# Normalising beside the reads of PSUM, and nine unread products at the start of a fused attention and expert kernel

## What was changed

Three things change. On POOL, the memset of `ones` comes first and has a semaphore; TensorE waits for it and makes nine products of `ones` with itself, 512 columns each, into a PSUM bank, which nothing reads, before it begins with the setup. On POOL in the attention stage, the normalisation of tile i stands in iteration i, behind the pair's small operations and one scatter, with the other scatters behind it; it stood first in iteration i+1. On VectorE, the pair's operations on SBUF (chosen experts, mask, reciprocal square root) all stand ahead of the reciprocal, the maximum and bias of the next tile stand ahead of the rows' arithmetic, and behind the reciprocal come first the operations that read PSUM.

```diff
--- before.py
+++ after.py
@@ -199,7 +199,7 @@
         FA, FB, FO = 0, 2, 4
 
 
-        names = """consts_ready ctx_loaded wk_loaded wq_loaded wv_loaded wo_loaded small_loaded vT_zeroed
+        names = """ones_ready consts_ready ctx_loaded wk_loaded wq_loaded wv_loaded wo_loaded small_loaded vT_zeroed
         setup_done_pe setup_copied setup_hi setup_lo gate_lo gate_c_ready ln1_stats ln1_chain ln1_ve ln1_r0 ln1_act ln1_ready
         xn_ready xT_ready xhi_ready xlo_ready scores_ready max_ready bias_ready gx_ready e_ready rtot_ready
         pr_ready pT_ready pT_copied y_ready x1_ready x1_stored logit_ready st_ready mv_ready ve_ready
@@ -401,9 +401,9 @@
 
         @block.gpsimd
         def _(pool):
+            nc.gpsimd.memset(ones[:, :], 1.0).then_inc(s["ones_ready"], 1)
             nc.gpsimd.memset(ident[:, :], 0.0)
             nc.gpsimd.memset(before[:, :], 1.0)
-            nc.gpsimd.memset(ones[:, :], 1.0)
             nc.gpsimd.memset(head0[:, :], 0.0)
             nc.gpsimd.memset(pad[:, :], 0.0)
             nc.gpsimd.memset(rows[:, :, :, :], 0.0)
@@ -438,20 +438,10 @@
                     rows[:, wp, tile, :], None).then_inc(scattered[wp], 16)
 
             def body(i, q, live, pair, part):
-                if live(-1):
-                    t, sl = i - 1, (q + 1) % 2
-                    pool.wait_ge(s["rtot_ready"], t + 1)
-                    nc.gpsimd.tensor_tensor(
-                        prob[:, sl, 0:HL].rearrange("p (h l) -> p h l", h=H), prob[:, sl, 0:HL].rearrange("p (h l) -> p h l", h=H),
-                        rtot[:, sl, :].unsqueeze(2).to_broadcast([P, H, L]), ALU.mult).then_inc(s["pr_ready"], 1)
                 if pair(4):
                     w, wp = pair(4)
                     pool.wait_ge(s["ve_ready"], w + 1)
                     nc.gpsimd.tensor_tensor(r2[:, wp, :], ve2[:, wp, :], minus_half[:, :], ALU.pow).then_inc(s["r2_ready"], 1)
-                if pair(7):
-                    w, wp = pair(7)
-                    scatter(wp, 1, 0)
-                    scatter(wp, 1, 1)
                 if pair(6):
                     w, wp = pair(6)
                     pool.wait_ge(s["xn2_hi"], w + 1)
@@ -466,12 +456,27 @@
                     pool.wait_ge(s["share_chain"], w * 2 + 2)
                     nc.gpsimd.tensor_tensor(notes(rows[:, wp, :, :], 0), share_ch[:, wp, :, 0, :], share_ch[:, wp, :, 1, :],
                                             ALU.add).then_inc(s["payload_ready"], 1)
+                if pair(7):
+                    w, wp = pair(7)
+                    scatter(wp, 1, 0)
+
+                if live(0):
+                    t, sl = i, q % 2
+                    pool.wait_ge(s["rtot_ready"], t + 1)
+                    nc.gpsimd.tensor_tensor(
+                        prob[:, sl, 0:HL].rearrange("p (h l) -> p h l", h=H), prob[:, sl, 0:HL].rearrange("p (h l) -> p h l", h=H),
+                        rtot[:, sl, :].unsqueeze(2).to_broadcast([P, H, L]), ALU.mult).then_inc(s["pr_ready"], 1)
+                if pair(6):
+                    w, wp = pair(6)
                     pool.wait_ge(s["rows_filled"], w + 1)
                     pool.wait_ge(s["payload_ready"], w + 1)
                     pool.wait_ge(s["rows_ready"], w + 1)
                     pool.sem_inc(s["issued_pool"], 1)
                     scatter(wp, 0, 0)
                     scatter(wp, 0, 1)
+                if pair(7):
+                    w, wp = pair(7)
+                    scatter(wp, 1, 1)
 
             attend(pool, body)
 
@@ -717,6 +722,12 @@
                     v.tensor_tensor(parts(wp)[:, :, D:2 * D], xn2[:, :, :], parts(wp)[:, :, 0:D], ALU.subtract).then_inc(s["rows_filled"], 1)
                     dve.wait_ge(s["one_e_ready"], w + 1)
                     v.reciprocal(share[:, wp, :, 0:1].rearrange("p t k -> p (t k)"), one_e[:, wp, :]).then_inc(s["share_ready"], 1)
+                if pair(4):
+                    w, wp = pair(4)
+                    dve.wait_ge(s["max8_ready"], w * 2 + 2)
+                    dve.sem_inc(s["issued_dve"], 1)
+                    for n in range(2):
+                        v.max_index(arg8[:, wp, n, :], max8[:, wp, n, :], logit[:, wp, n, :]).then_inc(s["arg8_ready"], 1)
                 if part(-1):
                     ex, quarter = part(-1)
                     dve.wait_ge(s["w_hi_ready"], ex * 4 + (quarter + 1))
@@ -724,42 +735,35 @@
                                            one(w_hi, ex * 4 + quarter), ALU.mult, ALU.subtract).then_inc(s["w_lo_ready"], 1)
                 if pair(4):
                     w, wp = pair(4)
-                    dve.wait_ge(s["max8_ready"], w * 2 + 2)
-                    dve.sem_inc(s["issued_dve"], 1)
-                    for n in range(2):
-                        v.max_index(arg8[:, wp, n, :], max8[:, wp, n, :], logit[:, wp, n, :]).then_inc(s["arg8_ready"], 1)
+                    dve.wait_ge(s["arg8_ready"], w * 2 + 2)
+                    v.tensor_copy(arg[:, wp, :, :], arg8[:, wp, :, 0:TOPK]).then_inc(s["arg_ready"], 1)
+                    dve.wait_ge(s["r2_ready"], w + 1)
+                    v.scalar_tensor_tensor(nt2[:, wp, :], r2[:, wp, :], -0.5, ve2[:, wp, :], ALU.mult, ALU.mult).then_inc(s["nt_chain"], 1)
                     v.tensor_tensor(diff[:, wp, :], max8[:, wp, :, 1:2].rearrange("p t a -> p (t a)"),
                                     max8[:, wp, :, 0:1].rearrange("p t a -> p (t a)"), ALU.subtract).then_inc(s["diff_ready"], 1)
-                    dve.wait_ge(s["r2_ready"], w + 1)
-                    v.scalar_tensor_tensor(nt2[:, wp, :], r2[:, wp, :], -0.5, ve2[:, wp, :], ALU.mult, ALU.mult).then_inc(s["nt_chain"], 1)
-                    dve.wait_ge(s["arg8_ready"], w * 2 + 2)
-                    v.tensor_copy(arg[:, wp, :, :], arg8[:, wp, :, 0:TOPK]).then_inc(s["arg_ready"], 1)
-                if live(0):
-                    t, sl = i, q % 2
-                    dve.wait_ge(s["e_ready"], t + 1)
-                    need(dve, s["pr_ready"], t - 1)
-                    v.reciprocal(rtot[:, sl, :], tot[:, sl, :]).then_inc(s["rtot_ready"], 1)
-                if pair(4):
-                    w, wp = pair(4)
                     dve.wait_ge(s["nt_chain"], w * 3 + 1)
                     v.tensor_tensor(nt2[:, wp, :], nt2[:, wp, :], r2[:, wp, :], ALU.mult).then_inc(s["nt_chain"], 1)
                     dve.wait_ge(s["arg_ready"], w + 1)
                     need(dve, s["payload_ready"], w - 1)
                     v.tensor_tensor(chosen[:, wp, :, :, :], iota_e[:, :].unsqueeze(1).unsqueeze(1).to_broadcast([P, 2, TOPK, E]),
                                     arg[:, wp, :, :].unsqueeze(3).to_broadcast([P, 2, TOPK, E]), ALU.is_equal).then_inc(s["chosen_ready"], 1)
+                    dve.wait_ge(s["nt_chain"], w * 3 + 2)
+                    v.scalar_tensor_tensor(rstd2[:, wp, :], nt2[:, wp, :], 1.5, r2[:, wp, :], ALU.add, ALU.mult).then_inc(s["nt_chain"], 1)
+                    dve.wait_ge(s["chosen_ready"], w + 1)
+                    need(dve, s["rank_ready"], w - 1)
+                    v.tensor_tensor(mask[:, wp, 1:3, :], chosen[:, wp, :, 0, :], chosen[:, wp, :, 1, :], ALU.add).then_inc(s["mask_ready"], 1)
+                if live(0):
+                    t, sl = i, q % 2
+                    dve.wait_ge(s["e_ready"], t + 1)
+                    need(dve, s["pr_ready"], t - 1)
+                    v.reciprocal(rtot[:, sl, :], tot[:, sl, :]).then_inc(s["rtot_ready"], 1)
+
                 if live(-2):
                     t, n, wp = i - 2, q % 2, (q - 2) // 2 % 2
                     dve.wait_ge(s["y_ready"], t + 1)
                     v.tensor_tensor(one(x, t), ps[:, BY, 0:D], one(x, t), ALU.add).then_inc(s["x1_ready"], 1)
                     dve.wait_ge(s["gx_ready"], t + 1)
                     v.tensor_tensor(logit[:, wp, n, :], ps[:, BY, D:DX], gx[:, (q + 2) % 4, :], ALU.add).then_inc(s["logit_ready"], 1)
-                if pair(4):
-                    w, wp = pair(4)
-                    dve.wait_ge(s["nt_chain"], w * 3 + 2)
-                    v.scalar_tensor_tensor(rstd2[:, wp, :], nt2[:, wp, :], 1.5, r2[:, wp, :], ALU.add, ALU.mult).then_inc(s["nt_chain"], 1)
-                    dve.wait_ge(s["chosen_ready"], w + 1)
-                    need(dve, s["rank_ready"], w - 1)
-                    v.tensor_tensor(mask[:, wp, 1:3, :], chosen[:, wp, :, 0, :], chosen[:, wp, :, 1, :], ALU.add).then_inc(s["mask_ready"], 1)
                 if pair(5):
                     w, wp = pair(5)
                     dve.wait_ge(s["rank_ready"], w + 1)
@@ -773,33 +777,29 @@
                     dve.wait_ge(s["x1_ready"], t + 1)
                     dve.sem_inc(s["issued_dve"], 1)
                     v.bn_stats(stats2[:, sl, :], one(x, t)).then_inc(s["st_ready"], 1)
+                if live(1):
+                    t, sl = i + 1, (q + 1) % 2
+                    scores = ps[:, BS + 2 * sl:BS + 2 * sl + 2, 0:HALF].rearrange("p b (h l) -> p b h l", l=L)
+                    dve.wait_ge(s["scores_ready"], t + 1)
```

(32 more changed lines are left out.)

## What the kernel has to compute

```python
def reference(x, ctx_768, Wq, Wk, Wv, Wo, bo, gate_kernel, w0, w1, wo):
    h = layernorm(x)                                  # (4, 1024, 256)
    q, k, v = heads(h @ Wq), heads(ctx @ Wk), heads(ctx @ Wv)
    a = softmax(q @ k.T * 64 ** -0.5) @ v             # 77 keys a head
    x = x + merge(a) @ Wo + bo
    h = layernorm(x)
    top, idx = top_k(h @ gate_kernel, 2)
    weights = scatter(softmax(top), idx)              # 0 for six experts of eight
    y = einsum(silu(h @ w0[n]) * (h @ w1[n]), wo[n])  # for each expert n
    return x + sum_n(weights[n] * y[n])
```

## The kernel as it stood

| what | before |
|---|---|
| median of 3 runs (lowest to highest) | 584.98 us (582.81 to 586.39) |
| the profiled execution: its time, its span | 586.99 us, 585.3 us |
| TensorE (PE) busy | 497.2 us, 85% |
| VectorE (DVE) busy | 314.5 us, 54% |
| ScalarE (ACT) busy | 304.1 us, 52% |
| GpSimd (POOL) busy | 261.7 us, 45% |
| mean granted clock of TensorE | 0.968 |

### Its profile

How to read it: one execution, slowest core, us unless ns; L and a number is a source line. 1 busy time by engine, 2 the same in 40 slices (tenths; PEclk the granted TensorE clock), 3 DMA queues, 4 the chain that set the end, 5 groups by cost and what they waited for, 6 DMA issues and landing times. The chain is left out here.

```text
span 585.3 us, 12538 instructions
## 1 busy us (share of the span) xinstructions
PE 497.2 (85%) x2880; PEld 328.1 (56%) x2881; DVE 314.5 (54%) x933; ACT 304.1 (52%) x947; POOL 261.7 (45%) x276
## 2 busy tenths in 40 slices
PE   6999699788878788770499899999999999999981
PEld 2477477666656566550256455556556556655651
DVE  1045369999999999997132333333333333333320
ACT  2354798887887787741143443444344444434430
POOL 6000034876767776877122444334433433443442
PEclk9999999999999999985699999999999999999996
DMA  8900023434335344324278998897988897988972
GB/s 262 350 1 1 0 91 101 148 114 136 130 104 169 102 145 135 96 77 161 65 118 127 121 143 144 129 136 130 136 126 136 130 137 126 150 134 127 130 106 36
DMA packets 158910, 71.85 MB, mean 123 GB/s; under 512 B 127853, under 2 KB 152098, under 8 KB 158882
## 3 DMA queue, kind: packets, MB, share of 16 engines
q1 hardware_dynamic: 134785, 52.66, 40.4%
q0 software_dynamic: 13296, 18.23, 18.3%
q10 hardware_dynamic: 10800, 0.63, 1.5%
HBM read 18.93 MB, written 24.63 MB: 74 GB/s over the span
## 5 line engine op out<-in xcount | busy, mean ns | idle before, releaser
L928 PE MATMUL ps<-w_hi,a_hi 128*128 x568 | 186.4, 328 | 25.9 <-DMA a_hi<-expert_rows 18.4
L499 POOL DMA_INDIRECT out<-x,note x71 | 110.6, 1557 | 189.1 <-DMA out<-x,note 71.7
L929 PE MATMUL ps<-w_lo,a_hi 128*128 x568 | 186.3, 328 | 0.0
L930 PE MATMUL ps<-w_hi,a_hi 128*128 x568 | 186.1, 328 | 0.0
L851 DVE SCALAR_TENSOR_TENSOR stage<-ps,stage 128x512 f32<-128x512 f32 x71 | 49.1, 691 | 142.0 <-PE ps L930 130.6
L939 PE MATMUL ps<-b_all,pT 128*128 128x264 f32 (+1 forms) x320 | 80.1, 398 | 20.7 <-DVE logit L755 19.8
L609 ACT ACTIVATE stage<-stage 128x512 f16<-128x512 f32 x71 | 44.7, 630 | 98.2 <-DVE stage L851 96.8
L928 PEld LDWEIGHTS ps<-w_hi,a_hi 128*128 128x128 f16 x568 | 55.8, 98 | 67.3 <-issue 31.9
L560 ACT ACTIVATE prob<-ps,bias 128x77 f32<-128x77 f32 x256 | 79.1, 336 | 24.4 <-DVE bias L802 24.2
L606 ACT ACTIVATE stage<-ps 128x512 f32<-128x512 f32 x71 | 42.4, 597 | 79.1 <-PE ps L930 74.3
L939 PEld LDWEIGHTS ps<-b_all,pT 128*128 128x128 f32 x320 | 59.4, 193 | 34.2 <-issue 15.7
(11 more groups left out here) (164 smaller groups left out, 625.6 us busy)
## 6 DMA issues: line engine op xcount, KB each, us to landing
stage<-in_L_ffn_w_kernel SPq DMA_DIRECT2D x16, 512.0 KB, 4.0
x<-in_x SPq DMA_DIRECT2D x4, 1024.0 KB, 9.8
stage<-in_L_ffn_wo_kernel SPq DMA_DIRECT2D x8, 512.0 KB
out<-x SPq DMA_DIRECT2D x32, 128.0 KB, 3.0
expert_rows<-pad SPq DMA_DIRECT2D x11, 136.0 KB, 7.5
a_hi<-expert_rows SPq DMA_TRANSPOSE x71, 4.1
note<-expert_rows ACTq DMA_DIRECT2D x71, 1.0 KB, 3.0
a_hi<-stage SPq DMA_TRANSPOSE x71, 3.5
```

The costliest lines, as they stand in the source:

```text
L499: nc.gpsimd.indirect_dma_start(out[:, :], bass.IndirectOffsetOnAxis(ap=note_u[:, sl, 1:2], axis=0), yo[:, sl, :], None, compute_op=ALU.add ...
L928: mm(dst, hi, w_hi_, start=first, stop=False)
L929: mm(dst, hi, w_lo_, start=False, stop=False)
L930: return mm(dst, lo, w_hi_, start=False, stop=final)
```

## A guess before measuring

The prediction took TensorE, slow, as the limit in the setup and VectorE in the attention stage, with the expert stage untouched. It summed 585 - 14 (setup) - 18 (attention) = 553 us, range 540 to 569 us.

## Measured

The edit saved 5.6% of the run time.

| | before | after |
|---|---|---|
| median (lowest to highest) | 583.89 us (582.12 to 586.39) | 550.74 us (549.64 to 553.15) |
| span of the profiled execution | 585.3 us | 548.5 us |

The runs of before are here the three shown above and one more, taken beside the runs of after. The ratio is 0.9435, with a 95% interval of 0.9384 to 0.9485: 33 us less.

What follows compares the result with a forecast made beforehand.

Steps and rivals of the forecast that it cites:

- 14 us in the setup: Setup, limited by a slow TensorE: nine unread products during the first load bring the clock step forward, 14 us saved.
- 18 us in the attention stage: Attention stage, limited by VectorE: each tile falls from 6.2 to 5.6 us, 0.55 us times 32 is 18 us.
- operations far too long for their size: VectorE, attention stage: L708 at 2.29 us and 32-element L779 at 1.68 us, partly stall while POOL normalised for 1.22 us.
- The 2.29 us that the prediction read for the scaling: VectorE's L708 in the attention stage: took 2.29 us, part of it stall while POOL normalised for 1.22 us.
- the 5.6 us that a tile was to take: Attention stage: VectorE drops to 4.9 us a tile, ScalarE and TensorE also need 4.9 us; 5.6 us expected.
- serial ring of maximum, exponentials and reciprocal: Attention stage: maximum, exponentials, reciprocal, next maximum stay serial, one reason to expect 5.6 us a tile, above 4.9 us.
- batch-norm statistics might still meet POOL: Attention stage: the statistics may still meet POOL's work, one reason to expect 5.6 us a tile; no separate size given.
- The factor of 32: Attention stage: the gain of 0.55 us a tile was multiplied by 32, giving 18 us.
- Loads stopped it no more than before: Setup: loads should not stop the saving; x's second quarter, behind the output projection's weights, landed at 16.54 us.
- the clock's step from 1.2 to 2.4 GHz: TensorE in the setup: products falling from 1.36 us to 0.54 us each were read as the clock stepping up.
- The 29.3 us that were to shrink by 14: Setup, between TensorE's rows at 6.59 and 35.91 us: an earlier clock step shrinks 29.3 us to about half.
- The way to a slower time: Clock does not step up and POOL, behind scatters, holds TensorE 0.3 us a tile: 595 us; slower by over 1%: 0.04.

## Review

### Why the prediction was right

**The time.** 553 us was predicted, in a range of 540 to 569 us, and 550.7 us was measured. Two gains were added up, 14 us in the setup and 18 us in the attention stage (from the first transposes of a tile to the first expert product). They came to 12.7 and 22.7 us in the two profiles, 1.4 us more in the expert stage, which has no change. That the sum is within 3 us is partly luck: in the medians the setup gave 9 us only, 5 less than forecast, and the attention stage 4.7 us more.

**Main cause: VectorE was held while POOL normalised.** The attention stage, 22.7 of the 36.8 us between the two profiles, became shorter because POOL's normalisation now runs, nearly always, beside operations of VectorE that it does not hold up. The prediction read this from operations far too long for their size, and it was right. The two worst are `row_ch`, the product of 32 elements that gives the rows of the tokens, and `xn2`, the scaling of the second layernorm (`xn<-x,mv,rstd`). Groups of VectorE before (line, operation, tiles, shapes and count; busy us, mean ns; idle us):

```profile
L779 DVE TENSOR_TENSOR row_ch<-chosen,row_of 128x32 f32<-128x32 f32 x16 | 19.9, 1243 | 0.0
L708 DVE TENSOR_SCALAR xn<-x,mv,rstd 128x256 f32 x16 | 18.2, 1182 | 0.0
...
L708 DVE TENSOR_SCALAR xn<-x,mv,rstd 128x256 f32<-128x256 f32 x16 | 11.0, 730 | 0.0
...
L711 DVE TENSOR_TENSOR lead<-diff,rstd 128x2 f32<-128x2 f32 x16 | 5.9, 366 | 0.0
```

The same groups after:

```profile
L713 DVE TENSOR_SCALAR xn<-x,mv,rstd 128x256 f32<-128x256 f32 x16 | 6.4, 441 | 0.0
...
L713 DVE TENSOR_SCALAR xn<-x,mv,rstd 128x256 f32 x16 | 5.8, 406 | 0.0
...
L797 DVE TENSOR_TENSOR row_ch<-chosen,row_of 128x32 f32<-128x32 f32 x16 | 4.0, 250 | 0.0
...
L716 DVE TENSOR_TENSOR lead<-diff,rstd 128x2 f32<-128x2 f32 x16 | 2.5, 157 | 0.0
```

These four groups alone lost 36.3 us (55.0 to 18.7). Before, 11 of the 16 `row_ch` overlap a normalisation from its start to its end and take 1.68 to 1.70 us, and four that meet none take 0.17 to 0.19 us. The 2.29 us that the prediction read for the scaling are two operations, one of 0.4 us and one held to 2.0 us. With the normalisation cut to 8 of 616 columns, and both engines' orders and the scatters left as they were, VectorE's busy time fell from 314.5 to 275.6 us and the attention stage from 222.3 to 199.1 us; after the change it is 199.7 us, with the full normalisation. Neither order does it alone: with POOL's new order alone the stage took 208.6 us, and an operation on 2 elements was held to 690 ns instead; with VectorE's alone it took 219.0 us, as `xn2` was still held (1,181 ns) and TensorE waited 20.9 us for the normalisation behind two scatters. That wait was 18.6 us before and is 3.0 us after; with the short normalisation it was 11.6 us, so TensorE's earlier release may have a part in the 23.3 us, which no run splits off.

Which operations are held agrees with what the Trainium skill states in "SBUF — State Buffer", section "Who interferes with whom": a VectorE instruction with two SBUF inputs contends with a GpSimd instruction that reads SBUF, one in a mode that uses both ports contends with GpSimd, and the second to come is blocked. `row_ch` has two SBUF inputs (1,243 ns held, 250 after); the scaling `xn2` has one and was held as well (up to 2,093 ns against a median of 407), which fits the second case, though no run here shows the mode. On who is blocked the records differ: one `row_ch` of before begins at 155.50 us, POOL's normalisation at 155.90 us, and yet `row_ch` was the one held, to 157.18 us, just behind POOL's end at 157.12 us:

```profile
155.90 1.22 POOL L444 TENSOR_TENSOR prob<-prob,rtot 128x616 f32<-128x616 f32 x1
```

POOL's recorded spans are rough, so this stays open.

**The size of the attention gain: 18 predicted, 22.7 measured.** The 18 us were 0.55 us a tile (6.2 to 5.6 us) times 32. The mis-sized term is the 5.6 us that a tile was to take, because the serial ring of maximum, exponentials and reciprocal would stay and the batch-norm statistics might still meet POOL. From the sixth reciprocal to the last, a tile took 6.15 us before and takes 5.24 us after, so 0.9 us was gained, and 23.6 us over these 26 tiles. The statistics took 427 ns, 425 before, though 29 of the 32 now run beside a normalisation: they were not held. The factor of 32 was too large: over the first five tiles, with 4.2 to 5.5 us each before and 4.2 to 4.7 after, only 1.0 us was gained, and the ends of the stage took 1.9 us more.

**The setup: 14 predicted, 12.7 measured in the profiles, 9 in the medians.** The mechanism was right: with the nine products alone the setup fell from 63.2 to 50.5 us. Loads stopped it no more than before, as forecast: TensorE waited 0.8 us for one, 0.9 us before. Two steps of the reading were wrong. First, the prediction took the fall of a product from 1.36 us (at 6.59 us) to 0.54 us (sixteen products of 64 rows from 35.91 us on) for the clock's step from 1.2 to 2.4 GHz; but the clock did not step up at 35.91 us. TensorE's records of that line before, whole (the columns are shortest, median and longest ns):

```profile
L911 PEld LDWEIGHTS ps<-w_hi,w_lo x32: 182/236/335, 35.9 to 43.8; 64*128 64x128 f32 x32
L911 PE MATMUL ps<-w_hi,w_lo x32: 419/494/880, 35.9 to 44.1; 64*128 64x308 f32 x32
```

Up to 39 us its weight loads had a median of 334 ns, as they have after where the granted clock reads 0.50 (23 to 27 us); from 40 us on they took 182 to 187 ns, and its products 419 ns. The step fell in the middle of this line, and what changed at 35.91 us was the product's shape: the records of 64 rows there start in twos, 10 to 20 ns apart. A product of the shape that was to be halved takes 0.76 us after, not 0.54; shorter transposes made up for part (1.97 us for eight before, 1.09 after). Second, one profile of before was taken as typical. With POOL's order alone and with VectorE's order alone, which have the same setup and no early products, the clock stepped up at about 19 to 20 us, and the setup took 55.6 us. Early products are worth 12.7 us against a late step and 5 us against that one; in the medians, 583.9 against 574.8 us, they are worth 9 us. The 29.3 us that were to shrink by 14 came to 17.1 us (6.10 to 23.18 us).

The Trainium skill, in "TensorE: Matmul & The Clock Gate", section "What's actually happening", has the lower clock as the default state, and activity as what lifts it. The traces agree in part: behind the early products the 128x128 float32 weight loads take 189 ns (second line) where they took 332 ns (first line).

```profile
L895 PEld LDWEIGHTS ps<-w_hi,w_lo x16: 286/332/333, 6.6 to 26.8; 128*128 128x128 f32 x16
L899 PEld LDWEIGHTS ps<-w_hi,w_lo x16: 186/189/192, 6.1 to 17.0; 128*128 128x128 f32 x16
```

But TensorE was busy for 34.4 of the first 40 us before, and its loads stayed at 334 ns up to 39 us. Why the clock rises at about 19 us in one execution and at about 40 us in another, no run here shows.

**The way to a slower time did not come about.** It had POOL normalise late behind its scatters and hold TensorE. TensorE's wait for POOL fell by 15.6 us, since a normalisation now follows its reciprocal closely. In the middle of the stage it starts 0.1 and 0.5 us behind the reciprocal's end, by turns (134.23 to 134.72 us in one tile); before, these were 3.3 and 1.2 us (154.71 to 155.90 us in one tile).

### What to carry to other kernels

Look in the profile for operations on a small tile with a long mean time (here 1.2 us for 32 elements), and at what the other engine does at that moment; the same operation elsewhere in the trace tells the time that it needs. Where VectorE and GpSimd both work on SBUF, order both lists, so that GpSimd's long operation runs beside VectorE's reads of PSUM: in the attention stage one list alone gave 3 or 14 us of 23. Before a step in a matmul's time is read as the clock, look at a weight load of one shape on both sides, and at more than one execution.

### What the runs showed of the hardware that was not expected

The granted clock in the profile is no proof of a high clock early in an execution. It reads 1.00 over the first 40 us before, where weight loads of 128x128 float32 took 332 ns; with the early products the same loads took 189 ns, also at 1.00. Its first entry seems to be a fall. So an execution with the lower mean granted clock can be the faster: with the short normalisation the runs at 0.960 and 0.964 took 557.1 to 557.8 us, and those at 0.968 and 0.971 took 564 to 565 us.

After the change the clock fell again during the setup. Stretches of after (us from:to, length, then each engine's busy time, granted clock, DMA, GB/s):

```profile
20.00:21.00 1.00, 0.45 (x5) 0.48 (x5) 0.23 (x1) 0.55 (x2) 0.00 (x0) 1.00 1.11 351
...
22.00:23.00 1.00, 1.00 (x6) 0.97 (x6) 0.00 (x0) 0.00 (x0) 0.00 (x0) 0.50 1.08 369
...
30.00:45.00 15.00, 15.00 (x61) 10.48 (x60) 9.20 (x31) 7.28 (x20) 0.00 (x0) 1.00 0.01 3
```

The granted clock is half of 2.4 GHz from about 22 to 28 us, behind a stretch in which TensorE waited 0.78 us and was 45% busy. The 16 products (32 records) that start at 23.18 us took 8.56 us in all, as before, when about the first half of them also ran at the lower clock: so the fall cost nothing against before. What a kernel would gain without it was not tried; with POOL's or VectorE's order alone, where the lower clock shows in fewer of these records, they took 7.64 and 8.00 us.
